# Grid attention with 1,024 tokens: inverse row sums turned on VectorE and spread through memory instead of by TensorE

### What does this kernel compute?

```python
def mha(x, qkv_w, proj_w, proj_b, rel_table, rel_idx):
    B, N, D = x.shape                       # grid block: 49, 1024, 128
    hd = D // NUM_HEAD                      # 32
    qkv = (x @ qkv_w.T).reshape(B, N, 3, NUM_HEAD, hd).transpose(2, 0, 3, 1, 4)
    q, k, v = (qkv[0], qkv[1], qkv[2])
    attn = jnp.einsum('bhnd,bhmd->bhnm', q, k) * hd ** 0.5
    bias = rel_table[rel_idx.reshape(-1)].reshape(N, N, NUM_HEAD).transpose(2, 0, 1)
    attn = jax.nn.softmax(attn + bias[None], axis=-1)
    out = jnp.einsum('bhnm,bhmd->bhnd', attn, v).transpose(0, 2, 1, 3).reshape(B, N, D)
    return out @ proj_w.T + proj_b

def tblock(x, ...):
    net = mha(x, ...) + x
    net = layernorm(net, ln_g, ln_b)
    shortcut = net
    net = net @ fc1_w.T + fc1_b
    net = net @ fc2_w.T + fc2_b
    return net + shortcut
```

### What does the change do?

VectorE takes the inverse row sums into a block of 32 columns, the other 16 zero, and turns it in squares of 32 x 32. Four transfers write the turned squares to a small array in device memory, and four more read it back, one for each head, each row given to the 32 partitions of its head (`inv_all`). VectorE multiplies `o_ps` with `inv_all` directly. The products of kind "r", the GpSimd repeat and ScalarE's copy of the half are gone. The remaining 16 products are put in another order, into the odd steps. TensorE's next value group in `o_ps` waits for VectorE's multiplication where it waited for ScalarE's copy.

```diff
 GSPAN = GW + (QT - 1) * RPT
 QG = 2
 GROUP = QG * NH
+SQUARE = 32
 LAG = GROUP + 2
 
 STAT_COLS = 512
...
 KINDS = ("w", "var", "y", "k", "q", "r", "pj", "cz", "v", "o", "t")
 
 
-GRID_TURNS = [("var", 0, -1, 0), ("w", 0, 1, 0), ("y", 0, -1, 0), ("w", 1, 1, 0), ("k", 0, 1, 0),
-              ("k", 1, 1, 0), ("v", 0, 1, 0), ("r", 1, -1, 0), ("pj", 1, -1, 0), ("cz", 1, -1, 0),
-              ("var", 1, -1, 0), ("y", 1, -1, 0), ("q", 0, 1, 0), ("q", 1, 1, 0), ("v", 1, 1, 0),
-              ("r", 0, 0, 0), ("pj", 0, 0, 0), ("cz", 0, 0, 0)]
-
-TURN_STEPS = [1, 2, 3, 5, 7, 9, 11, 12, 13, 15, 17, 19, 21, 23, 25, 26, 27, 29]
+GRID_TURNS = [("w", 0, 1, 0), ("var", 0, -1, 0), ("w", 1, 1, 0), ("y", 0, -1, 0), ("k", 0, 1, 0),
+              ("pj", 1, -1, 0), ("k", 1, 1, 0), ("cz", 1, -1, 0), ("q", 0, 1, 0), ("var", 1, -1, 0),
+              ("q", 1, 1, 0), ("y", 1, -1, 0), ("v", 0, 1, 0), ("pj", 0, 0, 0), ("cz", 0, 0, 0), ("v", 1, 1, 0)]
+
+TURN_STEPS = range(1, 32, 2)
 KT_RUN = 2
 BLOCK_TURNS = [("v", 0, UPS, 0), ("o", 0, -3, 1), ("cz", 0, -4, 2), ("t", 0, -2, 0), ("t", 1, -2, 3),
                ("k", 0, UPS, 1), ("var", 0, -4, 2), ("pj", 0, -3, 0), ("q", 0, UPS, 3), ("y", 0, -4, 2)]
...
     probs_t = [sb(f"g_probs_t{g}", [P, NH, QT, QG * P]) for g in range(2)]
     row_min = sb("row_min", [P, 2])
     row_sum = sb("g_row_sum", [P, 2, UNITS])
-    row_inv = sb("g_row_inv", [P, 2, UNITS // 2])
-    inv_wide = sb("inv_wide", [P, QT // 2, P])
-    att_raw = sb("att_raw", [P, HALF])
+    row_inv = sb("g_row_inv", [P, 2, SQUARE])
+    inv_t = sb("g_inv_t", [P, 2, SQUARE])
+    inv_all = sb("g_inv_all", [P, HALF])
     att = sb("g_att", [P, HALF])
     z = sb("g_z", [P, HALF])
     sq = sb("g_sq", [P, HALF])
...
     turned = sem("g_turned")
     pt_copied = [sem(f"g_pt_copied{k}") for k in range(2)]
     group_done = sem("g_group_done")
-    att_copied = sem("g_att_copied")
+    cleared = sem("g_cleared")
     inverted = sem("g_inverted")
-    widened = sem("g_widened")
+    inv_turned = sem("g_inv_turned")
+    inv_out, inv_in = sem("g_inv_out"), sem("g_inv_in")
     res_made = sem("g_res_made")
     rstd_made = sem("g_rstd_made")
     fin_done = sem("g_fin_done")
...
         return (v, n // GROUP, n % GROUP) if there(v, NWIN) else None
 
     O_DONE = [LAG + UNITS // 2 - 1, LAG - 1]
+    INV_STEP = [UNITS // 2 + 2, 2]
+    INV_BLOCKS = P // SQUARE
 
     net1_tokens = bass.AP(net1.tensor, 0, [[HW * P, HW], [TPP * P, HW // TPP], [1, TPP * P]])
 
...
                 dst = net2[:, bass.ds(w * GT + half * HALF, HALF)]
                 sp.dma_start(dst, fin[:, half, :]).then_inc(stored[half], 16)
 
+            def inverse(v, half):
+
+                n = count(v, half)
+                sp.wait_ge(inv_turned, n)
+                for b in range(INV_BLOCKS):
+                    dst = bass.AP(inverses.tensor, half * (UNITS // 2) * P + b * SQUARE, [[P, UNITS // 2], [1, SQUARE]])
+                    sp.dma_start(dst, inv_t[b * SQUARE:b * SQUARE + UNITS // 2, half, :]).then_inc(inv_out, 16)
+                sp.wait_ge(inv_out, 16 * INV_BLOCKS * n)
+                if positive(n - 1):
+                    sp.wait_ge(taken["r"], n - 1)
+                for h in range(NH):
+                    src = bass.AP(inverses.tensor, half * (UNITS // 2) * P + h * P, [[0, HD], [NH * P, QT // 2], [1, P]])
+                    sp.dma_start(inv_all[HD * h:HD * (h + 1), :].rearrange("p (t q) -> p t q", q=P), src
+                                 ).then_inc(inv_in, 16)
+
             def body(w, wh, p):
                 if there(w - 1, NWIN):
+                    inverse(w - 1, 1)
                     store(w - 1, 0)
                 if there(w + 1, NWIN):
 
 
                     sp.wait_ge(taken["k"], count(w + 1, 1))
                     restack(sp, kstack[1 - p], kh, kl, slice(0, GT), K_COPIES, k_stacked)
-                if there(w - 1, NWIN):
-                    store(w - 1, 1)
+                if there(w, NWIN):
+                    inverse(w, 0)
                 if there(w + 1, NWIN):
                     sp.wait_ge(taken["q"], count(w + 1, 1))
                     restack(sp, qstack[1 - p], qh, ql, slice(0, GT), Q_COPIES, q_stacked)
+                if there(w - 1, NWIN):
+                    store(w - 1, 1)
                 if there(w + 2, NWIN):
                     load(w + 2)
 
...
                         at = half * HALF + n * P
                         mm = t.matmul(m_ps[:, n * P:(n + 1) * P], win[1 - p][:, at:at + P],
                                       qkv_t[:, 2 * P:3 * P], start=True, stop=True)
-                elif kind == "r":
-
-                    t.wait_ge(widened, count(v, half))
-                    for n in range(QT // 2):
-                        mm = t.transpose(m_ps[:, n * P:(n + 1) * P], inv_wide[:, n, :], c["ident"][:, :])
                 elif kind == "pj":
                     t.wait_ge(taken["r"], count(v, half))
                     mm = t.matmul(m_ps[:, :], proj_t[:, :], att[:, :], start=True, stop=True)
...
                             if g == 0:
                                 t.wait_ge(taken["v"], count(v, 1))
                             if g % 2 == 0 and positive(v * 2 + g // 2):
-                                t.wait_ge(att_copied, v * 2 + g // 2)
+                                t.wait_ge(taken["r"], v * 2 + g // 2)
                         for kt in range(first, first + KT_RUN):
                             for h in range(NH):
                                 mm = t.matmul(o_ps[HD * h:HD * (h + 1), col:col + QG * P],
...
                                 a.wait_ge(group_done, v * GPW + g - 1)
                         a.activation(probs_t[g % 2][:, h, 0:4, qi * P:(qi + 1) * P], t_ps[:, 0, :],
                                      ACT.Copy).then_inc(pt_copied[0], 1)
-                    for half in range(2):
-                        v = w - half
-                        if s == O_DONE[half] and there(v, NWIN):
-
-                            n = count(v, half)
-                            a.wait_ge(group_done, n * (GPW // 2))
-                            if positive(n - 1):
-                                a.wait_ge(taken["r"], n - 1)
-                            a.activation(att_raw[:, :], o_ps[:, :], ACT.Copy).then_inc(att_copied, 1)
                     if there(w, NWIN):
                         n = w * UNITS + s
                         a.wait_ge(biased, n + 1)
...
                     v_.wait_ge(high_made[kind], n)
                     v_.tensor_tensor(lo[:, cols], m_ps[:, :], hi[:, cols], ALU.subtract).then_inc(taken[kind], 1)
                 elif kind == "r":
-                    v_.wait_ge(made["r"], n)
-                    v_.wait_ge(att_copied, n)
+                    v_.wait_ge(group_done, n * (GPW // 2))
+                    v_.wait_ge(inv_in, 16 * NH * n)
                     if positive(n - 1):
                         v_.wait_ge(made["pj"], n - 1)
-                    v_.tensor_tensor(att[:, :], m_ps[:, :], att_raw[:, :], ALU.mult).then_inc(taken["r"], 1)
+                    v_.tensor_tensor(att[:, :], o_ps[:, :], inv_all[:, :], ALU.mult).then_inc(taken["r"], 1)
                 elif kind == "pj":
                     v_.wait_ge(made["pj"], n)
                     v_.wait_ge(res_made, v + 1)
...
                                        t_ps[:, 1, :].rearrange("p (k q) -> p k q", k=4)).then_inc(pt_copied[1], 1)
 
                     for _, kind, half, at in turns_at(w, s - 1) if s else turns_at(w - 1, UNITS - 1):
-                        if kind != "r":
-                            read_bank(kind, half, at, p)
-                    for _, kind, half, at in turns_at(w, s):
-                        if kind == "r":
-                            read_bank(kind, half, at, p)
+                        read_bank(kind, half, at, p)
                     for half in range(2):
 
-                        if s == (UNITS // 2 + 2, 2)[half] and there(w - half, NWIN):
+                        if s == O_DONE[half] and there(w - half, NWIN):
+                            read_bank("r", half, w - half, p)
+                        if s == INV_STEP[half] and there(w - half, NWIN):
                             v = w - half
+                            n = count(v, half)
                             pr = 1 - p if half else p
                             v_.wait_ge(exp_done, v * UNITS + (half + 1) * UNITS // 2)
-                            if positive(v):
-                                v_.wait_ge(widened, 2 * v + half - 1)
-                            v_.reciprocal(row_inv[:, half, :],
+                            if positive(n - 2):
+                                v_.wait_ge(inv_turned, n - 2)
+                                v_.wait_ge(inv_out, 16 * INV_BLOCKS * (n - 2))
+                            v_.reciprocal(row_inv[:, half, 0:UNITS // 2],
                                           row_sum[:, pr, half * UNITS // 2:(half + 1) * UNITS // 2]).then_inc(inverted, 1)
-
+                            v_.wait_ge(inverted, n)
```

(29 more changed lines are left out.)

### What does the profiler show before the change?

How to read it: one execution, slowest core, us unless ns; L and a number is a source line. 1 busy time by engine, 2 the same in 40 slices (tenths; PEclk the granted TensorE clock), 3 DMA queues, 4 the chain that set the end, 5 groups by cost and what they waited for, 6 DMA issues and landing times. The chain is left out here.

```text
span 5129.7 us, 120330 instructions
## 1 busy us (share of the span) xinstructions
PE 4788.7 (93%) x46382; PEld 3137.7 (61%) x46382; DVE 4148.9 (81%) x6648; ACT 4061.9 (79%) x6972; POOL 1014.2 (20%) x575
## 2 busy tenths in 40 slices
PE   2899999988999999999999999999999999999953
PEld 1677777755666666666666666666666666666633
DVE  5788888866888888888888888888888888888833
ACT  0677777766888888888888888888888888888854
POOL 0455555550110110111111111111111011011100
PEclk9999999998999999999999999999999999999976
DMA  6566666641111111111111111111111111111158
GB/s 228 137 167 160 158 158 160 166 112 44 48 37 43 47 38 45 43 39 48 40 42 44 42 44 41 42 48 36 42 48 38 42 47 38 46 42 40 34 243 365
DMA packets 213599, 421.55 MB, mean 82 GB/s; under 512 B 58800, under 2 KB 126896, under 8 KB 210352
## 3 DMA queue, kind: packets, MB, share of 16 engines
q1 hardware_dynamic: 195632, 359.84, 25.5%
q10 hardware_dynamic: 16400, 28.38, 1.5%
q0 software_dynamic: 1008, 25.69, 1.2%
HBM read 131.14 MB, written 77.07 MB: 41 GB/s over the span
## 5 line engine op out<-in xcount | busy, mean ns | idle before, releaser
L1120 DVE CUSTOM_DVE_ANT_0 g_score<-g_s_ps,gbias 128x1024 f32<-128x1024 f32 x1568 | 1918.8, 1224 | 568.2 <-PE g_s_ps L969 424.9
L1071 ACT ACTIVATE g_probs<-g_score,row_min 128x1024 f32<-128x1024 f32 x1568 | 1801.6, 1149 | 298.0 <-DVE row_min L1120 293.5
L953 PEld LDWEIGHTS g_t_ps<-ident,g_probs 128*128 128x128 f32 x12544 | 1453.4, 141 | 377.5 <-issue 70.0
L953 PE MATMUL g_t_ps<-ident,g_probs 128*128 128x128 f32 x12544 | 1649.6, 274 | 16.1 <-DVE g_probs_t L1130 13.5
L1053 ACT ACTIVATE g_probs_t<-g_t_ps 128x512 f32<-128x512 f32 x1568 | 932.8, 595 | 236.1 <-PE g_t_ps L953 230.0
L1130 DVE COPY g_probs_t<-g_t_ps 128x512 f32<-128x512 f32 x1568 | 1075.9, 686 | 3.1 <-PE g_t_ps L953 3.1
L969 PE MATMUL g_s_ps<-g_kstack,g_qstack 128*128 128x512 f16 x3136 | 942.0, 382 | 11.1 <-DMA g_qstack<-g_ql 10.5
L996 PE MATMUL g_o_ps<-g_probs_t,g_vals 128*32 128x256 f32 x12544 | 839.0, 385 | 0.0
L969 PEld LDWEIGHTS g_s_ps<-g_kstack,g_qstack 128*128 128x128 f16 x3136 | 243.1, 98 | 665.5 <-issue 421.7
L996 PEld LDWEIGHTS g_o_ps<-g_probs_t,g_vals 128*32 128x32 f32 x12544 | 327.5, 109 | 267.5 <-issue 123.7
L1162 POOL TENSOR_SCALAR inv_wide<-g_row_inv 128x512 f32<-128x512 f32 x98 | 146.5, 1495 | 1496.8 <-DVE g_row_inv L1147 1496.8
(11 more groups left out here) (139 smaller groups left out, 5723.8 us busy)
## 6 DMA issues: line engine op xcount, KB each, us to landing
stack<-parts SPq DMA_DIRECT2D x1024, 98.0 KB
chunk<-in_x SPq DMA_DIRECT2D x49, 512.0 KB, 8.3
strip<-in_x SPq DMA_DIRECT2D x32, 784.0 KB, 8.2
net<-done_strip SPq DMA_DIRECT2D x32, 784.0 KB, 4.4
tokens<-net SPq DMA_DIRECT2D x49, 512.0 KB, 4.0
g_kstack<-g_kh SPq DMA_DIRECT2D x392, 64.0 KB, 2.0
g_kstack<-g_kl SPq DMA_DIRECT2D x392, 64.0 KB, 2.0
g_qstack<-g_qh SPq DMA_DIRECT2D x392, 64.0 KB, 2.0
```

The costliest lines, as they stand in the source:

```text
L953: mm = t.transpose(t_ps[:, k, m * P:(m + 1) * P], probs[:, b, at:at + P], c["ident"][:, :])
L1071: a.activation(probs[:, b, :], score[:, b, :], ACT.Exp, bias=row_min[:, b:b + 1], scale=-1.0, accum_out=row_sum[:, p, s:s + 1]).then_inc(e ...
L1120: v_.tensor_tensor_reduce(score[:, b, :], s_ps[:, b, :], c["gbias"][:, h, at:at + GW, :].rearrange("p r c -> p (r c)"), 1.0, 3.0e38, ALU.a ...
```

### How fast was the old version?

| | |
|---|---|
| time, median of 3 runs | 5128.8 us (5122.3 to 5129.02) |
| the profiled execution: time, span | 5131.29 us, 5129.7 us |
| granted TensorE clock, mean over the span | 0.978 |
| busy, share of the span: TensorE, VectorE, ScalarE, GpSimd | 93%, 81%, 79%, 20% |
| L1162, GpSimd, `inv_wide`, 98 times | 146.5 us |
| L930, TensorE, the turns of `inv_wide`, 392 products of 128 columns | median 273 ns each, pipelined |

### What was predicted before the run?

The prediction took the grid stage to be bound by TensorE. From 5128.8 us it took off 136 for shorter windows and added 12 for VectorE falling behind, giving 5005 us, range 4965 to 5065.

### What happened to the run time?

Faster: a run takes 2.2% less time than it did.

The kernel after takes 5012.1 us (median of 4 runs, 5010.8 to 5014.3) against 5125.7 us before (four runs now, where the table above has three): ratio 0.9779, 95% interval 0.9767 to 0.979, so 113.5 us less. The profiled execution has a span of 5008.8 us against 5129.7.

A forecast was written before the change was run, and what follows sets the result against it.

The forecast's parts named there:

- TensorE sets the time: Grid stage: TensorE bounds the kernel, busy 986 of 1000 us at full granted clock, so its order of work counts.
- 16 products in 16 pairs of steps at 4.58 us make a window of 73.3 us: TensorE's grid-stage windows: one product in every odd step, 2.8 us less than 76.07, over 49 windows 136 us.
- VectorE, which now reads the half itself, falls behind in steps 8 to 10 and 24 to 26 and gives back 0.25 us a window, 12 us: VectorE's PSUM reads of the half: two steps and two reads take 5.2 us against 4.58; TensorE's next value group waits.
- The round trip through memory is hidden: Inverses' transfers: two in a row, each estimated at 2 to 3 us, against seven steps (16 us) between turn and use.
- The way to a slower kernel that the prediction named: Small transfers or sync queue order make inverses late, some 3 us in each of 98 halves: about 5300 us; slower 0.07.

### Why was the prediction right?

**The main cause.** In the grid stage the time is TensorE's order of work, and the change shortens it in two ways. The four products that turned the inverses leave a pair of steps twice in each of the 49 windows: the new way of spreading, with the old places kept, took 5055.3 us, 70.3 us less than before. The other 16 products come to stand one in every odd step: the old way of spreading, with the places made even, took 5071.0 us, 54.5 us less. Together these would be 124.8 us; the change as made brought 113.5 us (5125.7 to 5012.1), because the two parts together make a new stall that neither has alone. The windows show it without the stages around them: 76.07 us before, 1.63 less with the first part, 1.21 less with the second, and 2.47 less with both. With the inverses' turn on VectorE moved by two steps, which takes that stall away, it is 2.83 less (73.24 us), the two parts in full to 0.01 us.

**TensorE sets the time.** Right. It was busy 986 of 1000 us before and 996 after, at full granted clock both times (1.00). The share alone does not tell what can be gained: TensorE was idle for 1.4%, which is 1.05 us of a window, and yet 2.47 of 76.07 us left each window, since work can leave too. The Trainium skill, Perfetto Trace Analysis, section "Identifying the Most-Contended Engine", says that matmul busy time is not a good measure of how close TensorE is to its limit, because pipelined instructions look smaller in a trace. No run here tests that reason: of the 2.47 us, 1.62 were the two turns' products taken out. What told was the time from one start to the same start later.

**16 products in 16 pairs of steps at 4.58 us make a window of 73.3 us.** Right. A window takes 73.60 us after, 73.24 without the stall. Timelines of TensorE, kernel before and then kernel after, at the starts of the pairs told of here:

```profile
2396.21 0.61 PE L969 MATMUL g_s_ps<-g_kstack,g_qstack 128*128 128x512 f16 x2
...
2420.07 0.61 PE L969 MATMUL g_s_ps<-g_kstack,g_qstack 128*128 128x512 f16 x2
...
2424.64 0.61 PE L969 MATMUL g_s_ps<-g_kstack,g_qstack 128*128 128x512 f16 x2
...
2430.06 0.61 PE L969 MATMUL g_s_ps<-g_kstack,g_qstack 128*128 128x512 f16 x2
```

```profile
2428.37 0.60 PE L985 MATMUL g_s_ps<-g_kstack,g_qstack 128*128 128x512 f16 x2
...
2451.03 0.60 PE L985 MATMUL g_s_ps<-g_kstack,g_qstack 128*128 128x512 f16 x2
```

A pair with a turn took 5.42 us (2424.64 to 2430.06), and 4.61 without it, so 0.81 us twice a window. The five pairs around a window's start took 4.26, 5.50, 5.06, 4.26 and 4.78 us, 23.86 together (2396.21 to 2420.07): the first had no product, the second two, and TensorE waited for VectorE in the first and for ScalarE in the second and third. Now the same five products take 4.27, 4.77, 4.27, 4.77 and 4.58 us, 22.66 together (2428.37 to 2451.03), so 1.20 us less a window. Counting equal pairs caught both parts without telling them apart. The pairs are not in fact equal, and that the sum still comes so near is in part luck: shorter and longer ones nearly cancel.

**VectorE, which now reads the half itself, falls behind in steps 8 to 10 and 24 to 26 and gives back 0.25 us a window, 12 us.** This step failed: something is given back, but by another mechanism in another place, and that its size (16.9 us, below) comes near is luck. Up to the last window TensorE waits for no such read, and the pairs with such a read, and the pair behind each, take 4.57 to 4.61 us. With VectorE multiplying a ScalarE copy as before, and TensorE waiting for that copy, the time stayed at 5011.0 us. What gives time back is the turn itself, in step 18 of a window's 32, where VectorE reads a product of q as well. Timeline of VectorE, kernel after (start us, us, engine line):

```profile
2395.25 0.69 DVE L1137 COPY g_probs_t<-g_t_ps 128x512 f32<-128x512 f32 x1
2395.86 0.68 DVE L1093 TENSOR_TENSOR g_ql<-g_m_ps,g_qh 128x512 f16<-128x512 f32 x1
2396.46 0.24 DVE L1154 RECIPROCAL g_row_inv<-g_row_sum 128x16 f32<-128x16 f32 x1
2396.73 0.21 DVE L1157 STREAM_TRANSPOSE g_inv_t<-g_row_inv 128x32 f32<-128x32 f32 x1
2396.88 1.23 DVE L1127 CUSTOM_DVE_ANT_0 g_score<-g_s_ps,gbias 128x1024 f32<-128x1024 f32 x1
```

and of ScalarE behind it:

```profile
2398.15 1.15 ACT L1078 ACTIVATE g_probs<-g_score,row_min 128x1024 f32<-128x1024 f32 x1 [0.74 <-DVE row_min L1127]
...
2399.29 0.67 ACT L1052 ACTIVATE g_lnv<-g_m_ps,eps 128x512 f32<-128x512 f32 x1
2399.99 0.63 ACT L1056 ACTIVATE g_rstd<-g_lnv 128x512 f32<-128x512 f32 x1
2400.53 0.58 ACT L1069 ACTIVATE g_probs_t<-g_t_ps 128x512 f32<-128x512 f32 x1
```

Read downwards: the read of q, the reciprocal and the turn keep VectorE from the next scores until 2396.88; ScalarE waits 0.74 us for their extreme; then come its exponential and the two operations for the variance, so its copy of the turned tile begins at 2400.53 and TensorE, named as waiting for ScalarE, stands still. A pair takes 5.06 us in place of 4.58. With the turn moved by two steps, to one without a read, the pair took 4.74 us and the kernel 4995.2 us, 16.9 us less. With ScalarE given a pair without a read behind the variance instead, it stayed at 5013.6 us. So the engine named in the wait was not the one that started it, though its two operations for the variance are a part of the chain: with them alone that pair took 4.75 us in the kernel before, 0.17 over a clean one. The same turn in the same step made no such stall with the old places, where step 18 holds no read of VectorE's: there too the pair took 4.75 us. That is why 70.3 and 54.5 us do not add up.

**The round trip through memory is hidden.** Right. The sync queue's timeline of the kernel after (issues), and VectorE's use of the result:

```profile
2397.47 2.67 SPq L891 DMA_DIRECT2D inverses<-g_inv_t  x4
2401.18 1.74 SPq L897 DMA_DIRECT2D g_inv_all<-inverses  x4
```

```profile
2412.53 0.68 DVE L1099 TENSOR_TENSOR g_att<-g_o_ps,g_inv_all 128x512 f32<-128x512 f32 x1
```

The last load is issued by 2402.92 and lands in a median of 2.0 us, about 2404.9 by these rows; it is used at 2412.53, so some 7.6 us are to spare. Only once does VectorE wait for these transfers: 2.3 us in the last half of all, where no later window's work fills the time. Without any transfers, and with a constant in place of the inverses, the kernel took 5008.7 us against 5012.1, the same within its runs (5002.1 to 5014.8). The way to a slower kernel that the prediction named, inverses that come late, is thus closed. The Trainium skill, DMA: Bandwidth & Descriptors, section "Anatomy of one DMA — SWDGE (gpsimd) path", gives a transfer a fixed cost of about 2.0 us. That section is on transfers issued by GpSimd; here, from the sync queue, 64 KB landed in 2.0 us and the 2 KB store in 1.4 us, and the measurement decides.

What GpSimd's repeat (146.5 us of its time) was worth by itself was not tried alone. From 2000 to 3000 us of the trace before, no wait of TensorE names it.

### What carries over to other kernels?

Where TensorE is busy nearly all the time, count the time from one start to the same start later, pair of steps by pair, and see which pairs hold one product too many or none: making them even brought 54.5 us here, against 70.3 for taking products away. Work that is moved off TensorE should be put where its new engine has a step to spare: 0.45 us of VectorE (reciprocal and turn) in a step that also held a read cost 16.9 us over the kernel, and nothing was lost for the transfers by moving it two steps. When a wait names an engine, follow that engine's own idle time back one more stage before it is given the blame.

### What did the runs show of the hardware that was not expected?

Turning 128 x 32 numbers in squares on VectorE took 0.21 us, and a 2 KB store to device memory landed in 1.4 us, 0.6 us less than the 64 KB transfers into SBUF on the same queue. A read of PSUM by VectorE of 128 x 512 took 680 ns with its second operand in SBUF, the same for all five kinds that the kernel after has, and no longer than the 686 ns of a plain copy. With both operands in SBUF, when ScalarE's copy was put back, it took 681 ns, no less.
